# A selective-scan kernel: dt's sum between two scans, the last rows' samples interleaved, the image's load behind the first turn's loads

## The edit

Three places change. On VectorE the sum that finishes the coming chunk's dt moves from behind the second scan of pair 5 to ahead of it; dt times u stays behind that scan. At the end of the scans TensorE and ScalarE work on the last two rows' samples ahead of and between the last sums and the copy of y, instead of behind them; the last row's turning and convolving thirds are interleaved. In the output stage the loads of the next image are issued behind the first turn's loads of the gate and of the base.

```diff
--- before.py
+++ after.py
@@ -1183,15 +1183,19 @@
                 if fills:
                     pe.wait_ge(s["wc_loaded"], 16)
                 chunks(pe, body)
+                if fills:
+                    conv_taps(END.ahead(-1), 1)
+                    transpose_taps(END.ahead(-1), 2)
                 for p in range(PAIRS - LAG, PAIRS):
                     add_up(END, p)
                 if fills:
-                    conv_taps(END.ahead(-1), 1)
-                    transpose_taps(END.ahead(-1), 2)
                     conv_taps(END.ahead(-1), 2)
-                    for third in range(THIRDS):
-                        transpose_taps(END, third)
-                        conv_taps(END, third)
+                    transpose_taps(END, 0)
+                    transpose_taps(END, 1)
+                    conv_taps(END, 0)
+                    transpose_taps(END, 2)
+                    conv_taps(END, 1)
+                    conv_taps(END, 2)
 
             @block.scalar
             def _(act):
@@ -1315,12 +1319,16 @@
                 keep_dt(one)
                 decays(one, 0)
                 chunks(act, body)
+                if fills:
+                    take_samples(END.ahead(-1), 2)
+                    weigh(END, 0, 4 * PART)
+                    weigh(END, 4 * PART, 8 * PART)
+                    take_samples(END, 0)
                 keep_y(END)
                 if fills:
-                    take_samples(END.ahead(-1), 2)
-                    for third in range(THIRDS):
-                        weigh(END, 4 * PART * third, 4 * PART * (third + 1))
-                        take_samples(END, third)
+                    weigh(END, 8 * PART, 12 * PART)
+                    take_samples(END, 1)
+                    take_samples(END, 2)
 
             @block.vector
             def _(dve):
@@ -1370,9 +1378,10 @@
                             mul_b(x, p + 1)
                         elif coming.there:
                             mul_b(coming, 0)
+                        if coming.there and p == 5:
+                            finish_dt(coming)
                         scan(x, 2 * p + 1)
                         if coming.there and p == 5:
-                            finish_dt(coming)
                             dt_u(coming)
                         if fills and p == 3:
                             if x.ahead(-2).there:
@@ -1667,11 +1676,11 @@
                 for dst, src in ((cst, io["onorm"]), (avg, io["gn_avg"]), (wo, io["wo"])):
                     sp.dma_start(dst[:, :], src).then_inc(s["cst_loaded"], 16)
                 load_cols(0)
+                load_gate(0)
+                load_old(0)
                 x1 = io["x1"][nxt].rearrange("c (y x) -> c y x", x=W)
                 sp.dma_start(xp[0:C, 1:HR + 2, 1:W + 1], x1[:, 0:HR + 1, :]).then_inc(s["x_loaded"], 16)
                 sp.dma_start(xp[C:P, 0:HR + 1, 1:W + 1], x1[:, HR - 1:H, :]).then_inc(s["x_loaded"], 16)
-                load_gate(0)
-                load_old(0)
                 for dst, src in ((wb, io["wb"]), (avg2, io["grp_avg"]), (ccst, io["cst"])):
                     sp.dma_start(dst[:, :], src).then_inc(s["conv_cst_loaded"], 16)
                 for i in range(TURNS):
```

## What the kernel has to compute

```python
# layer 0: x = x + conv(sampled), nine taps per pixel
def tap(xi, yi, w):
    valid = (xi >= 0) & (xi <= W - 1) & (yi >= 0) & (yi <= H - 1)
    v = img[:, yc, xc]
    return v * (w * valid)[None]
sampled = jax.vmap(_bilinear_sample_one)(inputs, px, py)
out = jax.lax.conv_general_dilated(sampled, w_conv, window_strides=(k, k), ...)
# layer 1: x = x + (xb + yv @ out_proj_w) + y
xs = jnp.concatenate([xs, jnp.flip(xs, -1)], 1)          # 4 directions, 128 channels, L = 16384
dts, Bs, Cs = jnp.split(jnp.einsum('bkdl,kcd->bkcl', xs, x_proj_w), [DTRANK, DTRANK + DSTATE], axis=2)
dt = jax.nn.softplus(jnp.einsum('bkrl,kdr->bkdl', dts, dt_w) + dt_b[None, :, :, None])
A = -jnp.exp(A_logs)
def step(hst, inp):
    u, d, Bc, Cc = inp
    hst = hst * jnp.exp(d[..., None] * A) + (d * u)[..., None] * Bc[:, :, None, :]
    return (hst, jnp.einsum('bkdn,bkn->bkd', hst, Cc))    # 16 states
_, ys = lax.scan(step, h0, (u_t, dt_t, B_t, C_t))
yv = _ln(yv, out_norm_g, out_norm_b) * jax.nn.silu(z)
vss = xb + yv @ out_proj_w
```

## Baseline

| quantity | value |
| --- | --- |
| median of 3 runs | 37264.26 us (37263.23 to 37276.26) |
| profiled execution | 37282.6 us, span 37280.8 us |
| VectorE (DVE) busy | 33504.4 us, 90% |
| GpSimd (POOL) busy | 28472.4 us, 76% |
| ScalarE (ACT) busy | 26940.1 us, 72% |
| TensorE (PE) busy | 26827.3 us, 72% |
| scans, VectorE | 19578.7 us, 15872 of 1266 ns, idle before them 0.0 us |
| mean granted TensorE clock | 0.866 of full speed |

### One profiled run, no edit

How to read it: one execution, slowest core, us unless ns; L and a number is a source line. 1 busy time by engine, 2 the same in 40 slices (tenths; PEclk the granted TensorE clock), 3 DMA queues, 4 the chain that set the end, 5 groups by cost and what they waited for, 6 DMA issues and landing times. The chain is left out here.

```text
span 37280.8 us, 604898 instructions
## 1 busy us (share of the span) xinstructions
PE 26827.3 (72%) x138408; PEld 18013.1 (48%) x138408; DVE 33504.4 (90%) x32167; ACT 26940.1 (72%) x64788; POOL 28472.4 (76%) x17524
## 2 busy tenths in 40 slices
PE   4567777777767777677776777767777777776666
PEld 3345553555535555355544555445554455534443
DVE  2289997999969999799987999799997999979999
ACT  1168885788848888488875888668885888845555
POOL 6569993899929999299974999569993899936665
PEclk7789998889988899889988999888998899987777
DMA  4356664666646666466654666556664666644444
GB/s 120 90 173 198 203 204 136 197 199 204 203 139 193 200 204 198 141 195 202 204 184 153 197 202 204 157 178 197 203 203 137 196 200 204 204 125 152 159 161 154
DMA packets 3067310, 6684.52 MB, mean 179 GB/s; under 512 B 645626, under 2 KB 1424348, under 8 KB 3058532
## 3 DMA queue, kind: packets, MB, share of 16 engines
q1 hardware_dynamic: 2624228, 5467.96, 44.3%
q0 software_dynamic: 442368, 1208.55, 12.1%
HBM read 6049.07 MB, written 625.80 MB: 179 GB/s over the span
## 5 line engine op out<-in xcount | busy, mean ns | idle before, releaser
L1409 POOL TENSOR_TENSOR f_hc<-f_hs,f_hc 128x1024 f32<-128x1024 f32 x8192 | 19410.1, 2369 | 2154.5 <-DVE f_hs L1345 2029.2
L1345 DVE TENSOR_TENSOR_SCAN f_hs<-f_da,f_hs,f_pb 128x512 f32<-128x512 f32 x15872 | 19578.7, 1266 | 0.0
L1243 ACT ACTIVATE f_da<-f_dt,aneg 128x512 f32<-128x512 f32 x16384 | 10901.5, 713 | 3374.0 <-DVE f_hs L1345 3331.2
L1092 PE MATMUL f_pb<-f_parts,sel 96*128 96x512 bf16 x16384 | 6690.7, 426 | 7686.2 <-DVE f_hs L1345 7594.1
L1356 DVE TENSOR_TENSOR f_pb<-f_pb,f_dtu 128x1024 f32<-128x1024 f32 x8192 | 9907.8, 1209 | 92.5 <-PE f_pb L1092 86.8
L1103 PE MATMUL f_py<-ident,f_hc 128*128 128x128 f32 x65536 | 9849.6, 300 | 24.2 <-POOL f_hc L1409 24.1
L1397 POOL DMA_INDIRECT f_g<-table,f_now x8064 | 7906.5, 980 | 2276.1 <-issue 1305.0
L1103 PEld LDWEIGHTS f_py<-ident,f_hc 128*128 128x128 f32 x65536 | 8887.1, 157 | 914.2 <-issue 371.7
L1262 ACT ACTIVATE f_g<-f_g,f_wrow 128x64 f32<-128x64 f32 x32256 | 8386.4, 335 | 0.0
L1092 PEld LDWEIGHTS f_pb<-f_parts,sel 96*128 96x128 bf16 x16384 | 1612.8, 100 | 11819.4 <-DVE f_hs L1345 10916.5
L1133 PE MATMUL f_pcv<-f_smp,f_wc 128*64 128x128 f32 x16128 | 2797.3, 319 | 33.4 <-ACT f_smp L1270 32.8
(11 more groups left out here) (196 smaller groups left out, 20920.8 us busy)
## 6 DMA issues: line engine op xcount, KB each, us to landing
f_hc<-crows SPq DMA_DIRECT2D x8192, 512.0 KB, 3.6
ysum<-f_ybuf SPq DMA_DIRECT2D x1024, 256.0 KB, 4.1
f_ybuf<-ysum SPq DMA_DIRECT2D x768, 256.0 KB, 4.0
f_g<-table,f_now POOLq DMA_INDIRECT x8064
table<-a_rows SPq DMA_DIRECT2D x32, 2112.0 KB, 15.5
gatebuf<-e_gate SPq DMA_DIRECT2D x256, 256.0 KB, 2.1
h_sm<-ysum SPq DMA_DIRECT2D x224, 256.0 KB, 3.1
h_gate<-gatebuf SPq DMA_DIRECT2D x224, 256.0 KB, 3.1
```

The costliest lines, as they stand in the source:

```text
L1092: last = pe.matmul(pb[:, 2 * (p % 2) + j, :], sel[:, n:n + 1].to_broadcast([96, P]), parts[:, x.slot, :], start=True, stop=True)
L1243: act.activation(da[:, n % 4, :], dt[:, x.slot, :], ACT.Exp, scale=keep["aneg"][:, x.k * DST + n:x.k * DST + n + 1])\
L1345: dve.tensor_tensor_scan(turn(hs[:, n, :], x), turn(da[:, at, :], x), turn(pb[:, at, :], x), 0.0 if begins else hs[:, n, last_col:last_col ...
L1409: pool.tensor_tensor(hc[:, p, :], hs[:, 2 * p:2 * p + 2, :].rearrange("p a b -> p (a b)"), hc[:, p, :], ALU.mult).then_inc(s["hc_ready"], 1)
```

## Timing with the edit

The edit saved 0.92% of the run time.

The kernel after takes 36927.11 us (median of 6 runs, 36923.4 to 36930.92), the kernel before 37266.49 us in the same comparison: 339 us less, a ratio of 0.9908 with a 95% interval of 0.9896 to 0.9921.

The account below looks back on a forecast made before the run. The prediction took VectorE to bound the scan stage and summed 300 + 56 + 14 = 370 us, so 37264 - 370 = 36894 us. It gave no range, only a contrary case of 37350 us.

Parts of the forecast that it names:

- VectorE, 90% busy and with no idle time ahead of its scans, sets the pace of every chunk: Scan stage: other engines wait for VectorE's scans, so an interval lost or gained on VectorE counts in full, 1024 times.
- The size of the wait, 0.34 us a chunk: VectorE, dt times u behind dt's sum: a scan between them saves 0.34 us, times 896, about 300 us.
- The second scan of the pair ends 0.6 us later for its readers: Scan stage: its readers next deliver to VectorE more than 2 us later, so no cost was counted.
- The scans' end, 8 us an image and 56 us: Scans' end, 7 images: last rows' weighing moves into idle time and rounds overlap, about 8 us an image, 56 us.
- the first term: Scan stage: the wait of dt times u for dt's sum goes away, about 300 us.
- The image's load, 14 us: Output stage: gate waits of 133.7 us go, but statistics wait for the later image; 2 us an image kept, 14 us.
- The prediction's strongest way to the other side: Pair 5's later second scan delays TensorE or ScalarE for pair 7; VectorE waits 0.45 us a chunk, 37350 us; no chance given.

## Afterwards

### Why the prediction was near in its sum and wrong in some of its terms

The prediction said 36894 us, 370 us less; 36927.11 us was measured, 339 us less. The direction and the main cause hold: the largest part of the gain is the wait of dt times u for the sum next to it, which the scan between them now covers. With that move alone the kernel took 36984.48 us, 290 us less than the 37274.43 us of the kernel before, and the wait, 287.5 us in 896 places, no longer shows. The other two parts without it took 61 us off.

**VectorE, 90% busy and with no idle time ahead of its scans, sets the pace of every chunk, so each one gains in full: this step failed.** VectorE did set it before the change: half of one of GpSimd's eight products per chunk left out moved that kernel by 4 us (37270.15 against 37274.43 us). But GpSimd was only just behind. Its eight products and nine gathers take 29.47 us, and VectorE's chunk in turns 3 and 4 (the two that read the image in its stored layout) fell from 29.56 and 29.67 us to what would be 29.19 us, which is what it takes in these turns with half of one of GpSimd's products left out. GpSimd, at 29.47 us, then falls behind, TensorE stands at its unfinished products (24.1 us in all before, 640.6 us after, 540.9 us with the moved dt sum alone), and VectorE waits for the B rows that TensorE has queued behind them (86.8 us before, 167.0 us after). These turns came to 29.37 and 29.48 us a chunk, 0.2 us of gain where image 8, without gathers, gained 0.36 and 0.56 us. A third turn can be under 29.47 us since VectorE runs ahead at first: its chunks 4 to 12 took 29.20 us, its chunks 13 to 31 took 29.44 us. With half of one of GpSimd's eight products per chunk left out, the changed kernel took 36783.55 us, another 144 us less. GpSimd at 76% over the span looks free, but that is an average over stages. In 180 us of the eighth image, which has no gathers, it waited this long for scans before the change (total, times, longest):

```profile
POOL f_hc L1409 <- DVE f_hs L1345: 66.3, 50, 2.7
```

In 200 us of a third turn that has gathers it didn't wait for scans at all.

**The size of the wait, 0.34 us a chunk, was too small.** It was read from one chunk of a third turn. Over all 896 chunks in loops the product starts 0.92, 1.05, 0.93 and 1.05 us behind the sum in the four turns, and 0.60 us were left between neighbours after the change, so the wait alone cost 0.33 to 0.46 us. These are lines of the kernel before, the sum and the product of a fourth turn and then of a transposed one:

```profile
23523.88 0.66 DVE L1329 TENSOR_TENSOR f_pf<-f_pf,f_relu 128x512 f32<-128x512 f32 x1
23524.89 0.69 DVE L1333 TENSOR_TENSOR f_dtu<-f_pf,xm 128x512 f32<-128x512 f32 x1 [0.35 <-DVE f_pf L1329]
```

```profile
30047.54 0.69 DVE L1329 TENSOR_TENSOR f_pf<-f_pf,f_relu 128x512 f32<-128x512 f32 x1
30048.64 1.07 DVE L1333 TENSOR_TENSOR f_dtu<-f_pf,xm 128x512 f32<-128x512 f32 x1 [0.42 <-DVE f_pf L1329]
```

The starts are 1.01 and 1.10 us apart, not 0.93. With half of one of GpSimd's eight products left out in both kernels the change took 0.38, 0.58, 0.37 and 0.48 us off a chunk in the four turns, 0.45 us on average. The rest came from the product, which now hands over to the next scan 0.03 us earlier, and in the transposed turns from waits for B's rows that went away. This error and the one above cancel for the most part, and that is luck: the forecast had 896 chunks times 0.34 us, about 300 us; the stages from the first to the last dt sum are 433 us shorter between the two kernels with half of a GpSimd product left out, and 328 us between the two whole ones.

**The second scan of the pair ends 0.6 us later for its readers, and that costs nothing in the chunks: right.** With half of one of GpSimd's products left out in both kernels, the changed one's chunk in turn 3 is 0.37 us shorter, at least the whole wait.

**The scans' end, 8 us an image and 56 us: right, but the moved dt sum's own price there was left out.** The tails from the last scan's end to the last row, summed over the 7 images, come apart by the two changes:

| tails, us | dt sum left | dt sum moved |
| --- | --- | --- |
| work at the end in the old order | 168.5 | 199.4 |
| work at the end reordered | 103.0 | 135.5 |

The new order gives 65.5 us with the old dt sum and 63.9 us with the moved one. The moved dt sum costs 30.9 and 32.5 us, since GpSimd's last product then ends 7.3 to 8.8 us behind the last scan instead of 4.0 to 4.8 us, and the sums of the last products wait for it. With half of one of GpSimd's products in each chunk left out, its last product ends 3.7 us behind the last scan and the tails of the changed kernel take 100.9 us, about the 103.0 us of the kernel whose dt sum was left. The times agree: the ends and the load changed and the dt sum left took 37213.23 us, 61 us less, and with the dt sum moved they took off 57 us (36984.48 to 36927.11 us, from two comparisons whose kernels before were 8 us apart). So adding the terms was sound. What the sum lacked is a cost of some 30 us that the first term has at the images' ends.

**The image's load, 14 us: not settled, and small.** The wait for the gate (133.7 us) became one for the image (128.1 us) ahead of the statistics. The 7 output stages are 6.4 us shorter in the trace, but without any change in them they were also 8 us shorter when only the dt sum was moved, and 16 us shorter when only half of a GpSimd product was left out. No run changes the order of the loads alone. So these runs don't tell what the loads' order is worth.

The prediction's strongest way to the other side was that the last pair's decays or B rows come late, 0.45 us in each chunk, and make it 37350 us. It did not come about; VectorE was made to wait for TensorE in the middle of chunks, but by GpSimd's products, and by far less than was gained.

### What to carry to other kernels

Before a bottleneck engine's gain is multiplied by the number of rounds, put beside it what the next engine needs for its own round when it waits for nobody, the sum of its instructions and of the gaps that it makes itself: here 29.47 us stood under a round of 29.56 us, and of a gain of 0.37 us a round 0.20 us was left. Where a backlog can build up over a stage, look also at what its end waits for: it is paid there a second time, here with some 30 us. Read a wait's size in each kind of round, not in one. And don't use as a stage's boundary an instruction that the change moves.

### What the runs showed of the hardware

On VectorE an instruction that waits for the result of the one right ahead of it started 0.89 to 1.11 us behind the start of that instruction of some 0.67 us, in loops where the wait compares with a register and a semaphore increment of its own follows it. In the unrolled chunks, where the wait compares with a constant and no such increment follows, the same two start 0.69 to 0.74 us apart, and no wait is listed. One such pair:

```profile
12004.49 0.67 DVE L1329 TENSOR_TENSOR f_pf<-f_pf,f_relu 128x512 f32<-128x512 f32 x1
12005.20 1.06 DVE L1333 TENSOR_TENSOR f_dtu<-f_pf,xm 128x512 f32<-128x512 f32 x1
```

So the dependence by itself costs about 0.1 us over the 0.60 us between independent neighbours, and most of the price is that of the wait as the loop has it; no run separates the register from the increment. With a scan between them the same pair has no gap in the loop either, and neighbours start about 0.1 us before the recorded end of the one ahead. The Trainium skill, page VectorE: DVE Perf Modes, section on the DRAIN you can't avoid, reports that a semaphore signal after each of eight copies costs nothing over one after the last. The trace agrees for signals, as all of these instructions give one and still follow each other without a gap; what cost 0.33 to 0.46 us here, by turn, was the wait.

GpSimd's product of two f32 tensors of 1024 columns took 2.37 us on average, and in third and fourth turns the next started 3.53 us behind its start, with a gather of 0.98 us between them. The Trainium skill, page GPSIMD Engine Reference, section 3.1, has 4497 ns for an addition of 2048 f32 columns; half of it, 2.25 us as an estimate, is near the trace's 2.37 us.
